# The final layer norm and residual of a two-layer transformer stack, moved from a stage of its own into the last feed forward

### What does this kernel compute?

```python
def _layernorm(x, axis=-1, eps=1e-5):
    m = jnp.mean(x, axis=axis, keepdims=True)
    v = jnp.var(x, axis=axis, keepdims=True)
    return (x - m) / jnp.sqrt(v + eps)

def _layer(x, wqkv, qs, ksc, wo, lg, lb, w1, b1, w2, b2):
    ...                                   # x = x + local attention
    h = shift_token(x)
    h = (h - mu) / jnp.sqrt(var + 1e-05) * lg + lb
    h = h @ w1 + b1
    a, g = jnp.split(h, 2, axis=-1)
    h = a * jax.nn.gelu(g, approximate=False)
    x = x + h @ w2 + b2
    return x

x = x + _layernorm(attention(_layernorm(x)))      # this x is x1
x = x + _layernorm(two _layer calls on _layernorm(x))
```

### Which lines change?

The stage after the last feed forward is gone; its work is done tile by tile inside the second half (`l` 1, `tc` 1) of the last feed forward. DVE takes mean and variance by bn_stats: for tiles 0 to 7 after every second hidden slab, for tiles 8 to 15 half a tile behind each residual add. GpSimd makes the reciprocal root (`pow` with -0.5) and the shift, ACT scales `x_sb` in place, DVE adds x1, and SyncE both reads x1 and stores the output, one tile at a time. The x1 buffers hold one tile each and lie where `ln4` was. The last tile is scaled, added and stored in two halves.

```diff
-    x1b = [ar(f"x1b{i}", (128, 4 * D), F32, i * 16384) for i in range(2)]
+    x1b = [ar(f"x1b{i}", (128, D), F32, 131072 + i * 4096) for i in range(2)]
...
 sync_program
-        sp.wait_ge(fV_x, 4 * NT)
-        for g in range(4):
-            if g >= 2:
-                sp.wait_ge(eV_y, 4 * (g - 1))
-            sp.dma_start(x1b[g % 2][:], d_x1[:, g * 4 * D:(g + 1) * 4 * D]).then_inc(D_x1b[g % 2], 16)
+        def store(i, n, w):
+            sp.dma_start(d_out[i * 128:(i + 1) * 128, n:n + w], xt(i)[:, n:n + w]).then_inc(D_out, 16)
+        sp.wait_ge(fP_T, 4 * 8)
+        for i in range(NT):
+            if i >= 2:
+                sp.wait_ge(eV_y, i - 1)
+                store(i - 2, 0, D)
+            sp.dma_start(x1b[i % 2][:], d_x1[:, i * D:(i + 1) * D]).then_inc(D_x1b[i % 2], 16)
+        sp.wait_ge(eV_y, NT - 1)
+        store(NT - 2, 0, D)
+        for n in range(2):
+            sp.wait_ge(eV_y, NT + n)
+            store(NT - 1, n * 512, 512)
+        sp.wait_ge(D_out, 16 * (NT + 1))
...
 pool_program
+        def last_root(i):
+            if i >= 2:
+                pool.wait_ge(eA_y, i - 1)
+            rsqrt(e_mv[i % 2], e_rs[i % 2], e_nm[i % 2], eV_mv, i + 1, eG_rs)
...
                     load_w1(l, tc, grp)
+                    if l and tc and grp < 10:
+                        last_root(grp - 2)
...
-        for g in range(4):
-            pool.wait_ge(eV_y, 4 * g + 4)
-            pool.dma_start(d_out[g * 512:(g + 1) * 512, :].rearrange("(n p) d -> p n d", p=128),
-                           bass.AP(x_sb, g * 4 * D, [[NT * D, 128], [D, 4], [1, D]])).then_inc(D_out, 16)
-        pool.wait_ge(D_out, 64)
+        for i in range(8, NT):
+            last_root(i)
...
 scalar_program
+        def last_norm(i):
+            w = 512 if i == NT - 1 else D
+            for n in range(0, D, w):
+                act.activation(xt(i)[:, n:n + w], xt(i)[:, n:n + w], AF.Identity, bias=e_nm[i % 2],
+                               scale=e_rs[i % 2])._wait_ge(eG_rs, i + 1).then_inc(eA_y, 1)
...
+                if l and tc and ht % 2 and 0 <= ht // 2 - 1 < 8:
+                    last_norm(ht // 2 - 1)
+            if l and tc:
+                for i in range(8, NT):
+                    last_norm(i)
...
-        for i in range(NT):
-            s1, mu, m2, var, rstd, nmr, t6, t7, s2 = bank(i % 2)
-            act.wait_ge(fV_x, 4 * NT)
-            if i:
-                act.wait_ge(eA_sq, i)
-            act.activation(sq_scr[:], xt(i), AF.Square, accum_out=t6).then_inc(eA_sq, 1)
-            act.wait_ge(eV_var, i + 1)
-            act.activation(var, var, AF.Sqrt, bias=c_eps, scale=1.0).then_inc(eA_std, 1)
...
 vector_program
+        def last_stats(i, n):
+            p = i % 2
+            if i >= 2 and n == 0:
+                dve.wait_ge(eV_mv, i - 1)
+            own.mark(dve.bn_stats(e_st[p][:, 6 * n:6 * n + 6], xt(i)[:, n * 512:n * 512 + 512])._wait_ge(
+                fV_x, 2 * NT + 2 * i + n + 1))
+            if n:
+                if i >= 2:
+                    dve.wait_ge(eG_rs, i - 1)
+                dve.bn_aggr(e_mv[p], e_st[p])._wait_ge(V_self, own.n).then_inc(eV_mv, 1)
+        def last_add(i):
+            dve.wait_ge(D_x1b[i % 2], 16 * (i // 2 + 1))
+            w = 512 if i == NT - 1 else D
+            for n in range(0, D, w):
+                dve.tensor_add(xt(i)[:, n:n + w], xt(i)[:, n:n + w], x1b[i % 2][:, n:n + w])._wait_ge(
+                    eA_y, i + 1 + n // 512).then_inc(eV_y, 1)
...
+                if l and tc and ht % 2 == 0:
+                    if ht // 2 < 8:
+                        last_stats(ht // 2, 0)
+                        last_stats(ht // 2, 1)
+                    if 0 <= ht // 2 - 2 < 8:
+                        last_add(ht // 2 - 2)
...
                     dve.tensor_add(xt(i)[:, n * 512:n * 512 + 512], xt(i)[:, n * 512:n * 512 + 512],
                                    pP[2 * (ii % 2) + n][:]).then_inc(fV_x, 1)
+                    if l and tc:
+                        last_stats(i, n)
+                        if n == 0 and ii:
+                            last_add(i - 1)
...
+            elif l:
+                last_add(NT - 1)
...
-        for i in range(NT):
-            ...
-            own.mark(dve.tensor_reduce(s1, xt(i), AX.X, ALU.add))
-            variance(b, eA_sq, i + 1, eV_var)
-            scale_shift(b, eA_std, i + 1)
-            ...
-            own.mark(dve.tensor_scalar_add(x1t, x1t, nmr))
-            own.wait()
-            dve.scalar_tensor_tensor(xt(i), xt(i), rstd, x1t, ALU.mult, ALU.add).then_inc(eV_y, 1)
```

More of the change, by code:

```diff
@@ L184, in build @@
     w2 = ar("w2bf", (128, NHT * D), BF16, 86016)
-    sq_scr = ar("sq_scr", (128, D), F32, 135168)
     ln4 = ar("ln4", (128, 4 * D), BF16, 131072)
-    x1b = [ar(f"x1b{i}", (128, 4 * D), F32, i * 16384) for i in range(2)]
+    x1b = [ar(f"x1b{i}", (128, D), F32, 131072 + i * 4096) for i in range(2)]
     pJ = [nc.alloc_psum_tensor(f"pJ{i}", [128, 512], F32) for i in range(2)]
@@ L202, in col @@
         return cols[:, i:i + n]
-    def bank(p):
-        return [col(10 * p + i) for i in range(9)]
     qn_eff, c_eps = col(108), col(110)
@@ L219, in build @@
     i_rden, i_r1, i_r2 = col(192, 4), col(196, 4), col(200, 4)
+    e_st = [col(12 * p, 12) for p in range(2)]
+    e_mv = [col(24 + 2 * p, 2) for p in range(2)]
+    e_rs, e_nm = [[col(28 + 2 * k + p) for p in range(2)] for k in range(2)]
     f_st = [col(400 + 12 * p, 12) for p in range(2)]
@@ L262, in build @@
     fP_T, fP_g, fP_a, fP_2 = [sem("fP_" + n) for n in ("T", "g", "a", "2")]
-    eV_var, eV_y, eA_sq, eA_std = [sem(n) for n in ("eV_var", "eV_y", "eA_sq", "eA_std")]
+    eV_mv, eG_rs, eA_y, eV_y = [sem(n) for n in ("eV_mv", "eG_rs", "eA_y", "eV_y")]
     NCONST = 9 + 2 * 4
@@ L1077, in scalar_program @@
                 ffn(l, tc)
-        for i in range(NT):
-            s1, mu, m2, var, rstd, nmr, t6, t7, s2 = bank(i % 2)
-            act.wait_ge(fV_x, 4 * NT)
-            if i:
-                act.wait_ge(eA_sq, i)
-            act.activation(sq_scr[:], xt(i), AF.Square, accum_out=t6).then_inc(eA_sq, 1)
-            act.wait_ge(eV_var, i + 1)
-            act.activation(var, var, AF.Sqrt, bias=c_eps, scale=1.0).then_inc(eA_std, 1)
     def vector_program(dve):
         own = Own(dve, V_self)
-        def variance(b, squares_sem, squares, signal):
-            s1, mu, m2, var, rstd, nmr, t6, t7, s2 = b
-            own.wait()
[L1095 to L1112, removed]
         def stats(st, mv, src, n, done, used):
```

### What does the profiler show before the change?

The page is one execution under the profiler, slowest core; times in us unless marked ns, Lnnn a source line. Parts: engine busy times, 40 slices in busy tenths (PEclk is TensorE's granted clock), DMA queues, the critical chain, the costliest instruction groups (busy, mean ns, idle before and its releaser), DMA issues.

```text
span 2516.0 us, 38021 instructions; the slowest of 8 cores (2506.2 to 2516.0 us)
## 1 busy us (share of the span) xinstructions
PE 2029.2 (81%) x14294; PEld 987.3 (39%) x14544; DVE 987.5 (39%) x1794; ACT 848.4 (34%) x1345; POOL 888.8 (35%) x1221
## 2 busy tenths in 40 slices
PE   2799999982688885599999996788873999999930
PEld 0345555540234443344444442344441444444410
DVE  0355555551355564322322212555554223322146
ACT  1355555651345553211121103455542111211011
POOL 2556666642777772100000007777741000000000
PEclk9899999995799998699999997999995999999975
DMA  9300000007500000254124327000002452054033
GB/s 193 87 9 18 18 18 18 18 27 121 83 8 8 8 4 14 55 78 76 39 38 73 58 49 119 7 8 8 6 1 51 68 87 51 11 83 62 1 116 151
DMA packets 76958, 122.29 MB, mean 49 GB/s; under 512 B 5532, under 2 KB 55324, under 8 KB 76272
## 3 DMA queue, kind: packets, MB, share of 16 engines
q0 software_dynamic: 64432, 89.60, 20.9%
q1 hardware_dynamic: 12352, 30.25, 3.7%
HBM read 167.50 MB, written 16.78 MB: 73 GB/s over the span
## 4 chain that ended last, share of the span: by engine, by line
PE 60%; POOL 18%; DVE 8%; issue 5%; DMA 4%; ACT 4%; SPq 1%; DVEq 0%; POOLq 0%; ACTq 0%; another core or an unknown queue 0%
PE pJ L681 6%; PE pX L898 5%; PE pJ L898 5%; PE pJ L823 4%; PE pJ L883 3%; PE pX L883 3%; PE tbf L883 3%; PE pS L883 3%; PE pJ L882 3%; PE pS L882 3%; PE tr L882 3%; PE pX L882 3%; POOL cols L493 2%; POOL i_t L484 2%; POOL i_t L489 2%
## 5 line engine op out<-in xcount | busy, mean ns | idle before, releaser
L1186 DVE TENSOR_REDUCE cols<-pS 128x2 f32<-128x768 f32 (+2 forms) x232 | 185.8, 801 | 254.7 <-PE pS L752 240.8
L405 POOL DMA_DIRECT2D w1bf<-w1p x44 | 39.1, 888 | 588.7 <-PE tbf L883 514.8
L1004 ACT ACTIVATE i_pt<-pX 128x768 bf16<-128x768 f32 (+2 forms) x232 | 159.0, 685 | 234.2 <-PE pX L778 223.2
L1133 DVE TENSOR_REDUCE cols<-pS 128x2 f32<-128x768 f32 (+2 forms) x128 | 115.1, 899 | 133.4 <-PE pS L614 119.9
L1287 DVE SCALAR_TENSOR_TENSOR geglu<-pX,b1a_sb,gelu 128x512 bf16<-128x512 f32 x88 | 62.0, 747 | 260.7 <-PE pX L883 260.7
L898 PE MATMUL pJ<-w2bf,geglu 128*128 128x512 bf16 (+1 forms) x686 | 158.0, 380 | 3.8 <-DVE x_sb L1295 2.2
L898 PE MATMUL pX<-w2bf,geglu 128*128 128x512 bf16 (+1 forms) x688 | 158.5, 380 | 1.0
L883 PE MATMUL pJ<-ln2T,w1bf 128*128 128x512 bf16 x352 | 138.0, 392 | 5.0 <-ACT ln2T L1047 4.2
L1060 ACT ACTIVATE gelu<-pS,b1g_sb 128x512 f32<-128x512 f32 (+1 forms) x88 | 55.6, 683 | 243.0 <-PE pS L883 243.0
L882 PE MATMUL pJ<-ln2T,w1bf 128*128 128x512 bf16 x336 | 131.7, 392 | 4.3 <-DVE ln2T L1275 4.3
L883 PE MATMUL pX<-ln2T,w1bf 128*128 128x512 bf16 x352 | 133.4, 379 | 0.7
(11 more groups left out here) (207 smaller groups left out, 4174.4 us busy)
## 6 DMA issues: line engine op xcount, KB each, us to landing
w1bf<-w1p POOLq DMA_DIRECT2D x40, 1024.0 KB, 8.5
w2bf<-w POOLq DMA_DIRECT2D x2, 5376.0 KB, 50.9
x_scratch<-x_sb SPq DMA_DIRECT2D x16, 512.0 KB, 2.6
x1b<-x_scratch SPq DMA_DIRECT2D x4, 2048.0 KB, 9.3
out<-x_sb POOLq DMA_DIRECT2D x4, 2048.0 KB, 10.1
h2B<-x_sb POOLq DMA_DIRECT2D x32, 254.0 KB, 2.7
i_wqkv<-wqkv POOLq DMA_DIRECT2D x2, 3072.0 KB, 25.8
x_sb<-x SPq DMA_DIRECT2D x1, 4096.0 KB, 61.2
```

Of the source, the lines that this page charges most:

```text
L1004: act.activation(bass.AP(IB[e // NT].pt[n % 3], 0, [[768, 128], [384, 2], [1, w]]), bass.AP(pX, 0, [[1024, 128], [512, 2], [1, w]]), AF.Ex ...
L1133: dve.tensor_reduce(o_mx[t % 2][:, 2 * pr:2 * pr + 2], bass.AP(pS, 0, [[1024, 128], [512, 2], [1, n]]), AX.X, ALU.max)._wait_ge(oP_s, 8 * ...
L1186: dve.tensor_reduce(i_mxp[e % 2][u % 2][:, u // 2 * 2:u // 2 * 2 + 2], bass.AP(pS, 0, [[1024, 128], [512, 2], [1, w]]), AX.X, ALU.max)._wa ...
```

### How fast was the old version?

| what | value |
|---|---|
| median of 3 runs | 2519.39 us (2517.87 to 2618.88) |
| profiled execution, its own time | 2517.55 us |
| its span on the slowest core | 2516.0 us (cores 2506.2 to 2516.0) |
| TensorE clock granted, mean over a core | 0.919 to 0.924 |
| busy over the span: PE, DVE, ACT, POOL | 81%, 39%, 34%, 35% |
| last half of the last feed forward, w1 part | about 2181 to 2335 us |
| within it, 2200 to 2270 us: PE, DVE, ACT, POOL busy | 69.63, 14.10, 13.33, 4.39 of 70 us |
| its w2 part, 2340 to 2407 us: PE, DVE, ACT, POOL busy | 66.68, 9.58, 0.00, 0.00 of 67 us |
| 2407 to 2516 us: PE, DVE, ACT, POOL busy | 7.06, 66.54, 22.73, 3.00 of 109 us |

### What was expected?

TensorE was taken to bound the kernel up to the last residual add, then a serial 101 us stage; leaving 7.3 us of it saves 93.7 us, taken as 92, giving 2427 us, range 2419 to 2441.

### Did it help?

Faster: a run takes 3.6% less time than it did.

| | kernel before | changed kernel |
|---|---|---|
| time, median | 2519.39 us (3 runs) | 2428.2 us (2426.49 to 2431.07, 4 runs) |
| ratio, 95% interval | 1 | 0.9642 (0.9619 to 0.9665) |
| profiled execution: time, span on the slowest core | 2517.55, 2516.0 us | 2431.07, 2429.2 us |
| spans of the eight cores | 2506.2 to 2516.0 us | 2411.9 to 2429.2 us |
| start of the last residual add, mean of the cores | 2411.7 us | 2412.8 us |

Ratios in this document are taken over undisturbed runs: two of the four runs of before, at 2618.88 and 2734.97 us, lie more than 1.5% above the fastest, so the median over all four, 2569.14 us, is not comparable.

What follows compares the result with a forecast made beforehand.

Steps and rivals of the forecast that it cites:

- the 1.7 us that the sum kept back for queueing of the last stores: At the span's end: 93.7 us earlier worked out, 92 taken, to allow for some queueing of the last stores.
- The whole old stage lies on the path: Behind the last residual add: all 101 us, from 2415.0 to 2516.0 us, lie on the path setting the end.
- The new work fits under TensorE: Last feed forward: DVE and ACT have room for fifteen tiles' work under 14 us w1 groups and 9.9 us w2 tiles.
- the way to the other side: Last half: traffic delays w1 loads, losing 6 us on 11 groups, 4 on 8 tiles; about 2525 us; slower: 0.01.
- The tail of one tile: Kernel end: only tile 15 remains, its statistics, GpSimd operations, scales, add, hand-overs and store taking about 7.3 us.
- The 0.4 us for other hand-overs: In tile 15's chain at the end: hand-overs outside the GpSimd operations cost 0.4 us of the 7.3.

### Why was the prediction right, and which term of it failed?

Predicted were 2427 us, with a range of 2419 to 2441; measured were 2428.2, and by ratio 0.9642 x 2519.39 = 2429.2. The mechanism held; the term that failed is the 1.7 us that the sum kept back for queueing of the last stores, which took nothing that can be seen, while a later arrival of the last residual add stood in no term. The main cause of the gain is the one that was named: a serial stage of 100.6 us behind the last residual add shrank to 7.6 us, because the work of 15 of 16 tiles was put under matmuls that left the other engines free. It is shown by leaving tiles behind: with all 16 tiles of the new form after the last add that stretch took 61.0 us, with eight 33.0, with one 7.6, about 3.5 us a tile. The stretch of TensorE before it kept its length.

- **The whole old stage lies on the path.** Right. In the kernel before (slowest core) nothing ran from 2414.32 us on but the last residual add and the stage: 12.6 us to the first finished tile, 9.62 of them the load of x1; 5.26 us for each of 15 more (2426.93 to 2505.85); 10.2 until the end, of which the landing of the last 2 MB took 7.2. The prediction said that the stage waits 9.62 us for x1; DVE was idle for 5.4 of them, as it took the first tile's statistics meanwhile, which leaves the sum as it is. Two lines of that chain:

```profile
2425.65 1.28 DVE x_sb L1342
...
2505.85 0.51 issue
```

- **The new work fits under TensorE.** Right, and the step on which all depended. DVE's busy time in a 70 us window of the w1 part rose from 14.10 to 25.47 us, and TensorE's stayed at 69.63. From the first w1 matmul to the last residual add each core took 231.4 to 231.5 us in both kernels where it began at full clock.
- **The added traffic could delay w1 (the way to the other side).** It did not: w1 loads in that half landed after 9.4 us on the mean of the cores before and after, against 14 us that the buffers allow, though the share of the DMA engines in 2200 to 2270 us rose from 0.52 to 0.75.
- **The tail of one tile, 7.3 us behind the last add's end.** A little long: 6.9 us (2422.26 to 2429.2). From the aggregation to the scale's start GpSimd's three operations took 1.3 us, not 1.4, and the store 2.4, not 2.6. The path through the halves was another than the one summed: one half scale and two half adds, 2.25 us, where two half scales and one half add were put at 2.0. The 0.4 us for other hand-overs hardly appeared.
- **1.7 us kept back for queueing of the last stores (93.7 us worked out, 92 taken).** This term failed: the last two stores landed 2.1 us after their issue, and the span ended 2.4 us after the last add. What cost about as much was not in the sum. In the profiled execution the last add started 1.0 us later on the mean of the cores, and on the slowest core at 2421.56 us, where the slowest of before had been at 2414.3. Most of it is older than the changed part: the first of these adds, in the first layer's feed forward, came 1.2 us later on the mean of the cores, and on that slowest core at 1218.1 us, where the same core had it at 1211.3 before. Over the cores 93 - 1.0 = 92.0 us is the gain, and the mean of the spans fell by 91.8 (2512.2 to 2420.4). So the agreement with 92 to the tenth is partly luck: the term was there for another reason, and what shifts the arrival from execution to execution stays open.

What the prediction did not separate: it spoke of the move alone, and the form is 39.6 of the 93 us. With the form alone (all tiles after the last add, the first two loads of x1 still early) the first tile is done 6.0 us after the last add starts in place of 12.6, a further tile takes 3.50 in place of 5.26 us (15 x 1.76 = 26.4), and from the last tile to the end pass 2.4 in place of 10.2 us: 6.6 + 26.4 + 7.8 = 40.8 on one core of each kernel. That holds only while the work stands by itself; once it is under the matmuls, tiles 0 to 14 of the new form cost nothing, and the last tile's short chain and small store remain of it. The store was tested: with four tiles a store from GpSimd's queue, as before, the stretch took 15.75 us in place of 7.6. Whether the old form would have fitted under the matmuls too was not tried.

Of the store's 8.1 us, 5.0 are its longer transfer at the end of the path; the rest lies before the issue and after the landing, in a run that changed the queue as well. The Trainium skill, page "DMA: Bandwidth & Descriptors", section "Bandwidth", advises batching transfers to 1 MiB or more for bandwidth. The trace does not contradict it as a rule for throughput, but at the end the rule would lose time: the last 2 MB landed 7.1 us after the issue and the last 256 KB 2.1, and between the smaller stores the DMA engines were far from full (a share of 0.29 in the w2 part).

### What carries over to other kernels?

Look at what runs behind the last instruction of the engine that bounds the kernel: all of it is on the path, whatever its shares of busy time say. Put each tile's share of it behind that tile's own last producer; here, with DVE and ACT a fifth busy, it was free, and what is left is one tile's chain, which is then worth shortening (half tiles, a small last store). Price what stays behind by the tile, and check afterwards that the bounding engine's stretch has kept its length.

### What did the runs show of the hardware?

The start of the half differed between cores in a way that was not expected. TensorE waits 2.2 us there for the last piece of `ln2T`, on all eight cores of both kernels. Two cores of the same execution of the changed kernel, first core 1, then core 4, each from the first matmul on:

```profile
core 1: us, PE busy (x) PEld busy (x) DVE busy (x) ACT busy (x) POOL busy (x), PEclk, DMA share, GB/s
...
2188.00:2192.00 4.00, 3.77 (x10) 1.44 (x11) 0.00 (x0) 0.00 (x0) 0.00 (x0) 0.57 0.01 4
```

```profile
core 4: us, PE busy (x) PEld busy (x) DVE busy (x) ACT busy (x) POOL busy (x), PEclk, DMA share, GB/s
...
2182.50:2186.50 4.00, 3.69 (x18) 1.70 (x19) 0.00 (x0) 0.00 (x0) 0.00 (x0) 1.00 0.02 4
```

After the same gap of 2.17 us one core got a granted clock of 0.57, most of the stretch at the lower of the two levels (1.2 GHz), and did 10 matmuls in the window; the other stayed at 1.00 (2.4 GHz) and did 18. It cost such a core 1.6 us of the half (233.0 against 231.4). It befell one core of eight in the profile of before, five in that of the changed kernel, five, one and three in the three experiments, so the changed part alone does not decide it; what does stays open.
